# Written-out loops, and f16 halves for the up products, in a fused ViT block

## What was changed

All loops of attention and of the feed-forward stage become Python loops, so that each engine's program is straight code with constant semaphore targets; the loops of the patch stage stay, and so does the loop that stores the result. The halves of w1 and of the feed-forward input become f16 (w1 times 32, the routing weights times 1/32). The low half of w1 is now made by VectorE within the patch stage, where GpSimd made it before.

```diff
-        w1_hi = sb("w1_hi", [128, FC * D], F32R)
-        w1_lo = sb("w1_lo", [128, FC * D], F32R)
+        w1_hi = sb("w1_hi", [128, FC * D], F16)
+        w1_lo = sb("w1_lo", [128, FC * D], F16)
...
-                    nc.scalar.activation(w1_hi[:, here], w1_raw[:, here], ACT.Copy).then_inc(w1_hi_done, 1)
+                    nc.scalar.activation(w1_hi[:, here], w1_raw[:, here], ACT.Copy, scale=W1_SCALE).then_inc(w1_hi_done, 1)
...
+                def low_w1(i):
+                    dve.wait_ge(w1_hi_done, i + 1)
+                    here = bass.ds(i * W1_PART, W1_PART)
+                    nc.vector.scalar_tensor_tensor(out=w1_lo[:, here], in0=w1_raw[:, here], scalar=W1_SCALE, in1=w1_hi[:, here],
+                                                   op0=ALU.mult, op1=ALU.subtract).then_inc(w1_lo_done, 1)
...
                 with dve.Fori(1, GROUPS) as g:
                     scale2(g - 1)
                     scale1(g)
+                    low_w1(g - 1)
...
-                with pool.Fori(0, GROUPS) as i:
-                    pool.wait_ge(w1_hi_done, i + 1)
-                    here = bass.ds(i * W1_PART, W1_PART)
-                    nc.gpsimd.tensor_tensor(w1_lo[:, here], w1_raw[:, here], w1_hi[:, here].bitcast(F32), ALU.subtract).then_inc(qkv_steps, 1)
...
-            FIRST, PAST = 3, GROUPS - 1
-
-            def all_slots(engine, slot, past):
-                for g in range(FIRST):
-                    for j in range(PAIRS):
-                        slot(g, j, g % 2)
-                with engine.Fori(FIRST, PAST - 1, 2) as g:
-                    for later in range(2):
-                        for j in range(PAIRS):
-                            slot(g + later, j, (FIRST + later) % 2)
-                for g in range(PAST, past):
+            def all_slots(slot, past):
+                for g in range(past):
                     for j in range(PAIRS):
                         slot(g, j, g % 2)
...
-            f_hi = sb("f_hi", [128, TOKENS], F32R, own)
-            f_lo = sb("f_lo", [128, TOKENS], F32R, own)
+            f_hi = sb("f_hi", [128, TOKENS], F16, own)
+            f_lo = sb("f_lo", [128, TOKENS], F16, own)
...
-                with pe.Fori(1, GROUPS - 2, 2) as g:
-                    group(g, 1)
-                    group(g + 1, 0)
-                group(GROUPS - 1, 1)
+                for g in range(1, GROUPS):
+                    group(g, g % 2)
...
-                with act.Fori(1, GROUPS) as g:
+                for g in range(1, GROUPS):
```

More of the change, by code:

```diff
@@ L52 @@
 W_SCALE = 8.0
+W1_SCALE = 32.0
 X_PAD = 16
@@ L150, in vit_tower @@
             x0_lo_done = sem("x0_lo_done")
-            qkv_steps = sem("qkv_steps")
+            w1_lo_done = sem("w1_lo_done")
             w1_hi_done = sem("w1_hi_done")
@@ L345, in _ @@
                     scale1(g)
+                    low_w1(g - 1)
                 dve.wait_ge(x0_hi_done, 1)
                 nc.vector.tensor_tensor(x_lo[0][:, 0:T], normed[:, 0:T], x_hi[0][:, 0:T], ALU.subtract).then_inc(x0_lo_done, 1)
+                low_w1(GROUPS - 1)
                 scale2(GROUPS - 1)
@@ L728, in _ @@
                 values(0, 0, 0)
-                all_slots(pe, slot, GROUPS + 1)
+                all_slots(slot, GROUPS + 1)
                 centre_h(LAST)
@@ L804, in keep_scales @@
                     act.wait_ge(spread_done, 2 * g + i + 1)
-                    nc.scalar.activation(scales[:, bass.ds(g, 1), i * T:i * T + T], psum[:, spread_bank(g, i), 0:T].unsqueeze(1), ACT.Copy).then_inc(scales_done, 1)
+                    nc.scalar.activation(scales[:, bass.ds(g, 1), i * T:i * T + T], psum[:, spread_bank(g, i), 0:T].unsqueeze(1), ACT.Copy,
+                                         scale=1.0 / W1_SCALE).then_inc(scales_done, 1)
                 def slot(g, j, odd):
@@ L833, in _ @@
                 high_values(0, 0, 0)
-                all_slots(act, slot, GROUPS + 1)
+                all_slots(slot, GROUPS + 1)
                 square_h(LAST)
@@ L944, in _ @@
                 low_values(0, 0, 0)
-                all_slots(dve, slot, GROUPS + 1)
+                all_slots(slot, GROUPS + 1)
                 add_residual(LAST)
@@ L992, in slot @@
                         rope_sum(g, j, Q)
-                for j in range(PAIRS):
-                    slot(0, j)
-                with pool.Fori(1, GROUPS) as g:
+                for g in range(GROUPS):
                     for j in range(PAIRS):
@@ L1008, in turn @@
                         sp.dma_start(turned[e::2, side, :], crossed[1 - e::2, side, :]).then_inc(turned_in[side], 16)
-                with sp.Fori(0, GROUPS) as g:
+                for g in range(GROUPS):
                     for j in range(PAIRS):
@@ L1135, in split @@
                     dve.wait_ge(f_hi_done, g + 1)
-                    nc.vector.tensor_tensor(f_lo[:, here], normed[:, here], f_hi[:, here].bitcast(F32), ALU.subtract).then_inc(f_split, 1)
+                    nc.vector.tensor_tensor(f_lo[:, here], normed[:, here], f_hi[:, here], ALU.subtract).then_inc(f_split, 1)
                 def scale(g, c):
@@ L1192, in group @@
                             split(g + 1)
[L1194 to L1197, removed]
+                for g in range(1, GROUPS):
+                    group(g, g % 2, more=g < GROUPS - 1)
                 low_hidden(GROUPS - 1, FC - 1)
@@ L1236, in _ @@
                         act.wait_ge(spread_done, 2 * LAST + i + 1)
-                        nc.scalar.activation(scales[:, LAST, i * T:i * T + T], psum[:, SPREAD[i], 0:T], ACT.Copy).then_inc(scales_done, 1)
-                with act.Fori(1, GROUPS) as g:
+                        nc.scalar.activation(scales[:, LAST, i * T:i * T + T], psum[:, SPREAD[i], 0:T], ACT.Copy, scale=1.0 / W1_SCALE).then_inc(scales_done, 1)
+                for g in range(1, GROUPS):
                     for c in range(FC):
```

## The program it belongs to

```python
h = tok(x)                              # shifted-patch conv 16x16 -> 128, layernorm, dense
h = h + attn(layernorm(h))              # rms norm, 8 heads of 64, rope, softmax, w_out
h = h + ffn(layernorm(h))

# ffn: 8 experts of 512 hidden units; all run for each token, w_in scaled by the router's two weights
probs = softmax(x @ Wg);  top_p = top_k(probs, 2);  top_p = top_p / sum(top_p)
for i in range(2):
    w_in = x * top_p[..., i:i + 1]
    h = gelu(einsum('btd,edf->ebtf', w_in, W1) + b1)
    out = out + einsum('ebtf,efd->btd', h, W2) + sum(b2)
```

## Where the time went without the edit

| | |
|---|---|
| time, median of 3 runs | 659.16 us (656.11 to 659.55) |
| the profiled execution's own time | 651.77 us |
| its span | 650.0 us |
| mean granted clock of TensorE | 0.979 |
| busy: TensorE, VectorE, ScalarE, GpSimd | 587.3, 489.9, 436.0, 439.5 us |
| feed-forward, one instruction: up scale (VectorE), gelu (ScalarE), add (GpSimd) | 968, 946, 1094 ns, 256 of each |
| instruction fetch queue | 44 packets, 0.72 MB |

### One profiled run, no edit

The page is one execution under the profiler, slowest core; times in us unless marked ns, Lnnn a source line. Parts: engine busy times, 40 slices in busy tenths (PEclk is TensorE's granted clock), DMA queues, the critical chain, the costliest instruction groups (busy, mean ns, idle before and its releaser), DMA issues. The chain is left out here.

```text
span 650.0 us, 17602 instructions
## 1 busy us (share of the span) xinstructions
PE 587.3 (90%) x5991; PEld 426.1 (66%) x6055; DVE 489.9 (75%) x783; ACT 436.0 (67%) x692; POOL 439.5 (68%) x432
## 2 busy tenths in 40 slices
PE   2799967999998889899868999999999999999997
PEld 1355524666665566666546787887878788787885
DVE  3432226877777567878459999999999999999995
ACT  0065563656556446655557788889888888988895
POOL 0011115978776637677217798998989899998996
PEclk9999997999999969999979999999999999999999
DMA  8978812211111111212030000000000000000000
GB/s 202 241 201 218 221 30 77 78 67 62 65 65 52 54 52 51 71 59 77 3 95 36 1 14 2 1 13 2 12 0 12 0 0 12 0 12 0 12 1 12
DMA packets 19480, 35.48 MB, mean 55 GB/s; under 512 B 3325, under 2 KB 12669, under 8 KB 19421
## 3 DMA queue, kind: packets, MB, share of 16 engines
q1 hardware_dynamic: 18016, 31.65, 16.3%
q10 hardware_dynamic: 1404, 2.98, 1.8%
HBM read 20.17 MB, written 1.61 MB: 34 GB/s over the span
## 5 line engine op out<-in xcount | busy, mean ns | idle before, releaser
L1250 POOL TENSOR_TENSOR hidden<-act_out 128x392 f32<-128x392 f32 x256 | 275.9, 1094 | 53.8 <-ACT act_out L1208 47.9
L1208 ACT ACTIVATE act_out<-scaled,vec 128x784 f32<-128x784 f32 x256 | 237.7, 946 | 47.7 <-DVE scaled L1145 24.5
L1145 DVE TENSOR_TENSOR scaled<-psum,scales 128x784 f32<-128x784 f32 x256 | 243.6, 968 | 15.0 <-PE psum L1081 9.3
L1100 PE MATMUL psum<-hidden,w_sb 128*128 128x392 f32 x384 | 157.0, 491 | 0.0
L1079 PE MATMUL psum<-f_hi,w_hi 128*128 (+1 forms) x256 | 144.2, 563 | 2.7 <-DVE f_lo L1136 2.2
L1081 PE MATMUL psum<-f_hi,w_lo 128*128 (+1 forms) x256 | 87.8, 343 | 0.0
L1080 PE MATMUL psum<-f_lo,w_hi 128*128 (+1 forms) x256 | 87.6, 342 | 0.0
L1100 PEld LDWEIGHTS psum<-hidden,w_sb 128*128 128x128 f32 x384 | 70.3, 188 | 0.8
L1079 PEld LDWEIGHTS psum<-f_hi,w_hi 128*128 128x128 f32 x256 | 49.0, 191 | 30.0 <-DVE f_lo L1136 2.3
L369 PE MATMUL psum<-patch,conv_w 120*128 120x392 f32 x128 | 54.6, 564 | 15.0 <-DVE conv_w L305 13.7
L859 DVE TENSOR_TENSOR crossed<-psum,const 128x392 f32<-128x392 f32 x64 | 35.8, 559 | 40.1 <-PE psum L581 34.6
(11 more groups left out here) (151 smaller groups left out, 1190.9 us busy)
## 6 DMA issues: line engine op xcount, KB each, us to landing
turned<-crossed SPq DMA_DIRECT2D x128, 98.0 KB, 2.0
patch<-in_patches SPq DMA_DIRECT2D x28, 367.5 KB, 4.4
shifts<-in_shifted_w SPq DMA_DIRECT2D x4, 600.0 KB, 12.9
scales<-in_w SPq DMA_DIRECT2D x8, 256.0 KB, 4.8
w_sb<-in_w SPq DMA_DIRECT2D x8, 256.0 KB, 5.7
out<-result SPq DMA_DIRECT2D x8, 196.0 KB, 1.9
patch<-in_patches ACTq DMA_DIRECT2D x4, 367.5 KB, 13.3
scales<-in_w_qkv ACTq DMA_DIRECT2D x1, 768.0 KB, 22.9
```

Of the source, the lines that this page charges most:

```text
L1100: pe.matmul(to, w2_sb[:, c, :], hidden[:, c % HIDDEN, :], start=(c == 0), stop=False).then_inc(down_done, 1)
L1145: nc.vector.tensor_tensor(scaled[:, c % DEPTH, :].rearrange("p (i t) -> p i t", i=2), psum[:, c % DEPTH, 0:T].unsqueeze(1).broadcast_to([1 ...
L1208: nc.scalar.activation(act_out[:, c % DEPTH, :], scaled[:, c % DEPTH, :], ACT.Gelu, bias=vec[:, V_B1 + c:V_B1 + c + 1]).then_inc(gelu_done, 1)
L1250: nc.gpsimd.tensor_tensor(hidden[:, c % HIDDEN, :], act_out[:, c % DEPTH, 0:T], act_out[:, c % DEPTH, T:2 * T], ALU.add).then_inc(hidden_d ...
```

## Measured

New time over old: 0.986, so faster.

The changed kernel takes 645.59 us (median of 4 runs, 644.28 to 647.74); the kernel before, timed beside it, 657.63 us. The ratio is 0.986, with a 95% interval of 0.982 to 0.990: 12 us faster. The profiled executions differ by only half of that, 650.0 us of span before and 643.6 after. The execution that was profiled of the kernel before is among its fastest (651.77 us, against 651.5 to 661.3 in all its timed runs).

A forecast was written before the change was run, and what follows sets the result against it. Attention was taken as a chain through all engines with TensorE fullest, the feed-forward stage as set by TensorE. Terms of 7 + 5 + 2 minus 0.5, about 13.5 us off 659.2, gave 645.5 us, range 636 to 654.

The forecast's parts named there:

- the stop at the loop's jump: Attention: TensorE stands 2.45 and 1.82 us at its loop's jump back; 4.3 us on the path, gone in straight code.
- the slow clock behind it: Attention: 10 us after the stops run at granted clock 0.53; at full clock the work needs some 4 us less.
- 7 counted: Attention: of 8 us from stops and slow clock together, 7 us taken as gain, since other engines have floors.
- at full clock: Attention: TensorE's work in the 10 us at clock 0.53 would need some 4 us less at the full 2.4 GHz.
- Feed-forward, f16: Feed-forward stage: f16 matmuls start closer together than f32r, 10 us for TensorE alone; 5 us counted because of VectorE's floor.
- Feed-forward, loops written out: Feed-forward stage: writing out the loops gives perhaps 2 us more, as they leave TensorE under 0.4 us idle in 50.
- Patch stage: Patch stage: low half of w1 moves from GpSimd to VectorE, busy a quarter of the time; at most 1 us lost.
- The way to the other side: Later groups: fetching longer straight code costs some ten stops like the 2.45 us one, about 668 us; slower had chance 0.06.

The follow-up runs named there:

- the first four experiments: Kernel before with only loops written out (650.72 us) or only f16 halves (650.89); hidden_lo subtractions left out of the changed kernel (637.35) and the loops-only one (644.74).

## Review

### Why the prediction was right in its sum and not in its terms

The prediction was 645.5 us, and 645.59 were measured. Direction and size hold; that it met the time to 0.1 us is luck, as the kernel before was timed at 657.6 us beside the change and not at the 659.2 from which about 13.5 us were taken off: the gain was 12.0 us. Main cause of the 12 us: two gains of about equal size in different stages, less a loss. The f16 halves alone, with all loops kept, brought the kernel to 650.9 us (from 657.4), and the loops alone written out, with the halves in f32r, to 650.7 us (from 657.4): 6.5 and 6.7 us, which add up to 13.2. What the second number hides is that written-out loops gain in attention and, by the traces, cost 3 to 4 us in the feed-forward stage.

*Attention: the stop at the loop's jump, 4.3 us, and the slow clock behind it, 4 us; 7 counted.* That the stop comes from attention's loops is shown: with loops kept and only the halves changed, TensorE again stood for 2.42 and 2.00 us with no releaser and the clock again fell to 0.60; in the six profiled kernels with attention written out neither stop is in the trace. In the two profiled executions attention gave 3.8 us: TensorE's idle time fell by 3.0 us, of 4.3 counted, and its busy time by only 0.85, of the 4 that a full clock was to give back. The clock dropped in other places instead, to 0.79 from 160 to 168 us and to 0.66 from 217 to 222 us, where it had been whole. The part "at full clock" of the term was thus counted as a sure gain and is one only in part.

The size over many runs stays open. Attention took 233.1 to 237.3 us (mean 235.2) in the six profiled executions with it written out, 237.4 and 241.3 us in the two with loops. The clock is only part of that spread: in the change and in the same kernel with one line of VectorE's moved TensorE was busy for 207.2 and 207.7 us of attention at the same mean clock of 0.96, and yet it took 233.6 and 237.3 us, the rest idle time. The times would give more than the traces: the run with the loops alone written out gained 6.7 us although its feed-forward stage was 3.2 us longer in the trace, which would leave some 10 us for attention if a single trace may be set beside medians. The step from the f16 halves alone (ratio 0.991) to the same with attention written out (0.986) is 0.5%, some 3 us, with intervals that overlap. Of the 12.0 us of the change the two traces show 6.4; where the other 5.6 lie is not shown. The profiled execution of the kernel before had a mean granted clock of 0.979, but the median of its 14 timed runs beside the first four experiments is 0.971, which fits a trace that is shorter than the median run. That the clock follows attention's loops is not shown: its median was 0.981 in the change, 0.983 with only the loops written out and 0.974 with only the f16 halves, but 0.973 in the change without VectorE's `hidden_lo` subtractions.

The Trainium skill, "Runtime: NRT & Kernel Launch", section "Instruction fetch mechanics", says that a taken branch to a target out of the current window makes the engine wait for a fetch, and that straight code is streamed ahead. The traces agree as far as they go: 2.42 to 2.45 us at the jump back, no such stop in straight code. In both kernels with loops a 16 KB fetch of the instruction queue begins shortly before each of the two stops (at 223.53 and 226.83 us in the kernel before, for stops that begin at 223.88 and 227.64; at 227.41 and 230.71 with the f16 halves alone, for 227.81 and 231.39). Whose instructions it brought the traces don't tell.

*Feed-forward, f16: 10 us for TensorE, 5 let through by VectorE.* Right in mechanism, a little low. With VectorE's 64 subtractions for `hidden_lo` (the low half of every fourth hidden chunk) left out, TensorE is busy for 200.00 of 200 us with f16 and 199.90 with f32r, and a group takes 36.11 us with f16 and 37.49 with f32r: 1.38 us, 11 us in eight groups. With the subtractions, 6.7 us of that came through with loops kept (312.14 to 305.41 us for the stage) and 5.9 with loops written out (315.38 to 309.43). VectorE is the new floor, as was said: 49.06 of 50 us busy.

*Feed-forward, loops written out: perhaps 2 us more.* This is the step that failed, in its sign. Writing out these loops costs 3.8 us with f16 (305.63 to 309.43 us for the stage, with attention written out in both) and 3.2 us with f32r (312.14 to 315.38). These are stages of one profiled execution each; with f16 the kept loops gave 36.95 us per group in two kernels, against 37.75. The whole times do not resolve it: with these loops put back alone the kernel took 644.00 us, ratio 0.986 like the change. The argument was that the loops leave TensorE under 0.4 us idle in 50; it counted VectorE as the next floor for the f16 term but not for this one, and it left out that VectorE's `hidden_lo` subtraction is no fixed cost. It takes 0.55 us at the least and 1.40 at the most, by when it begins against GpSimd's add: if an add is running, it ends some 0.42 us after that add. In the straight code the engines fall into a rhythm in which one subtraction a group begins with the add (1.39 us); with the loops kept none takes over 0.94 between 400 and 600 us. Moving one line of VectorE's, so that it makes `result` after the eighth chunk's scale and subtraction and not ahead of them, brought the group from 37.75 to 37.20 us and the longest subtraction to 0.93, with the same work everywhere: it is the order, not the amount of work. The eight subtractions of a group, by their means of 843 ns in the change, 752 with the line moved and 709 with the loops put back, differ by 0.73 and 1.07 us, enough for the 0.55 and 0.80 us by which the group is shorter. What sets the rhythm is not shown. The Trainium skill, "SBUF — State Buffer", section "Who interferes with whom", has the rule: a VectorE instruction with two inputs in SBUF and a GpSimd instruction that reads SBUF exclude one another, and the later one waits. The trace agrees: an add ran from 457.60 to 458.62 us, and the subtraction that began at 457.65 ended at 459.04, 1.39 us long where the shortest takes 0.55; and where the two began within 0.01 us of each other, at 463.40 us in the kernel before, it was the add that gave way and took 1.45 us.

*Patch stage, at most 1 us.* Right in the two traces: the first matmul of attention starts at 97.55 us, at 97.30 before, with eight subtractions of 0.68 us on VectorE. Over all eight profiled executions it starts between 96.4 and 99.0 us, so the term is not known more closely.

*The way to the other side: a fetch stop in each of some ten groups.* It did not come: no matmul of attention in the change had idle time with no releaser, and the straight code's two fetch queues moved 0.77 and 0.22 MB, 0.72 and 0.12 before.

So the sum was met with errors that cancel at least in part: the feed-forward loops were taken for 2 us of gain and cost nearly 4, while f16 gave 6 to 7 for 5. Attention gave 3.8 of its 7 in the traces and, by the times, may have given more; as 5.6 of the 12.0 us are not located, the sum is not closed.

### What to carry to other kernels

Write out a loop where the trace shows an engine standing at its jump with no releaser; where it shows no stop, writing out may change only the rhythm of the engines against one another, and that can cost (here over 3 us of 310 in the traces). When an engine is made faster, look at the one that is next, and ask which of its instructions stretch with what GpSimd is doing: a VectorE instruction whose duration varies as that of the subtraction here (0.55 to 1.40 us for the same shape) may hold a wait that the profile shows as work, and moving it by one instruction is a change worth a run. A clock that fell behind a stop is no sure gain when the stop goes, for it may fall elsewhere; compare the granted clock of many runs, not of one trace.

### What was not expected of the hardware

Weight loads of the same 128 x 128 shape take 189 ns as f32r and 98 ns as f16, and the f32r matmuls of 392 columns start 0.178 us apart (from 473.61 to 474.68 in six steps, in the kernel before), close to the load's 0.188, where the f16 ones start 0.165 apart. That the load sets the f32r pace is an inference from these numbers, and a loose one, as the load is shown longer than the step; no run tested it. The Trainium skill, "TensorE: Matmul & The Clock Gate", section "Weight-path perf modes — Fast Weight Load (FWL) and DoubleRow", has a faster weight load for inputs that are not FP32, and puts it at about twice the speed; 189 against 98 ns agrees, if f32r counts as FP32 there. The rows of the weight loads, 400 to 600 us (busy, mean ns), first of the kernel before, then of the change:

```profile
L1081 PEld LDWEIGHTS psum<-f_hi,w_lo 128*128 128x128 f32 x169 | 31.7, 188 | 0.0
```

```profile
L1076 PEld LDWEIGHTS psum<-f_hi,w_lo 128*128 128x128 f16 x170 | 16.6, 98 | 11.5
```
